# Row-wise tensors of a two-layer decoder in 7 tiles of 128 tokens, not in 8 batches of 112

### Which function is being tuned?

```python
# x (8, 112, 512), ctx (8, 375, 512); LN is _layernorm without weights
x = x + L0_attn(LN(x))         # 16 heads of 32, causal; ctx @ wo.T + bo
x = x + L0_xattn(LN(x), ctx)   # 16 heads; scores clipped to -50..50
                               # delta = rs * (o @ Wo.T + bo), then its own layer norm
x = x + L0_ffn(LN(x))          # below
x = x + L1_attn(LN(x))         # 32 heads, rope, bias, an offset in the softmax; out @ Wo.T
x = x + L1_xattn(LN(x), ctx)   # sigmoid(h @ wg.T) * (softmax attention @ wo.T)
x = x + L1_ffn(LN(x))          # (silu(h @ w_gate.T) * (h @ w_up.T)) @ w_down.T, inner width 2048

def L0_ffn(t):                 # H=512, NH=32, KVH=4, HD=128, E=32, TOPK=8, I=256
    h = rmsnorm(t)
    o = rope_causal_attention(h @ Wq, h @ Wk, h @ Wv)   # 8 query heads share a key head
    t = t + o @ Wo
    h = rmsnorm(t)
    w = top8(sigmoid(h @ Wr) + expert_bias), weights normed to a sum of 1
    return t + sum_e w[e] * (silu(h @ Wg[e]) * (h @ Wu[e])) @ Wd[e] + (silu(h @ Wsg) * (h @ Wsu)) @ Wsd
```

### Which lines change?

Row-wise tensors become `[P, NT, D]` with NT = 7: tile k holds tokens 128 k to 128 k + 127, and tiles cross the batches' borders. Every pass over them has seven instructions over 128 partitions instead of eight over 112; that holds for Norm, its statistics and transposes, the gate's projection, MoE's rows, choice, lists, sums and its shared expert (tiles 5 and 6 in the tail, not batches 5 to 7), and `add_back`. The loads and the store go by tiles.

The heads' outputs still arrive by batch. In `self_attention` and `cross_attention` `oT` becomes a ring of 384 columns (RT). `heads_out` writes batch b to columns from 112 b modulo 384, in two parts for batches 3 and 6. `out_rows` takes tile `at` once batch at + 1 is there, so nothing is projected after batch 0, and tile k follows batch k + 1. Additions, statistics and Norm's rows move one batch later with it.

In `group_attention` `oT_hi` and `oT_lo` hold two tiles, `[P, 2, GQ, P]`. `heads_high` and `heads_low` write batches 1 to 6 in two parts each (`parts_of`). `full_at` lists the tiles that are complete: none at iterations with n % 8 == 1, one at the others from n % 8 == 2, and the last of a group at the next group's first iteration, so 28 in all. The load buffer of the output weights is halved; pieces 2 and 3 of a group are loaded later, and each group's split is divided between its first two iterations.

SBUF addresses keep their places with spare space (`x_spare`), and constants that were made for a batch are made for a tile.

The core of the diff:

```diff
+RT = 3 * P
...
+NT = T // P
+ROWS_AT = SBUF_TOP - 4 * NT * D
+GATE_AT = ROWS_AT - 4 * NT * D
...
+def ring_parts(b):
+
+    at, left = b * S % RT, S
+    while left:
+        now = min(left, RT - at)
+        yield slice(at, at + now), slice(S - left, S - left + now)
+        at, left = (at + now) % RT, left - now
+
...
             if value and heads is None:
-                for b in range(B):
+                for b in range(NT):
                     act.wait_ge(v_mm, b + 1)
-                    act.activation(v_out[:, b, :], g.bank[4 + b % 4][0:S, :], ACT.Sigmoid).then_inc(v_done, 1)
...
             def heads_out(b):
                 dve.wait_ge(pv_done, SG * (b + 1))
                 dve.wait_ge(r_done, b + 1)
-                if b:
-                    dve.wait_ge(y_done, b)
-                dve.tensor_tensor(oT[:, :, :], ps_o[:, 0:KC * S].rearrange("p (c s) -> p c s", c=KC), r_T[:, :, :],
-                                  ALU.mult).then_inc(oT_done, 1)
-
-            def add(b):
-                dve.wait_ge(y_done, b + 1)
+                if (b + 1) * S > RT:
+                    dve.wait_ge(y_done, -(-((b + 1) * S - RT) // P))
+                for to, at in ring_parts(b):
+                    o = dve.tensor_tensor(oT[:, :, to], by_head(ps_o[:, 0:KC * S])[:, :, at], r_T[:, :, at], ALU.mult)
...
-            def out_rows(b):
-                pe.wait_ge(oT_done, b + 1)
+            def out_rows(at):
+                pe.wait_ge(oT_done, at + 2)
                 for k in range(KC):
-                    y = pe.matmul(ps_y[0:S, :], oT[:, k, :], wo[:, k, :], start=(k == 0), stop=(k == KC - 1))
+                    y = pe.matmul(ps_y[:, :], oT[:, k, tile(at % 3)], wo[:, k, :], start=(k == 0), stop=(k == KC - 1))
...
-                if n % SG == SG - 1:
-                    out_rows(n // SG)
+                if n % SG == SG - 1 and n >= SG:
+                    out_rows(n // SG - 1)
...
                 project_part(b + 1, 0, 8)
-                if b:
-                    out_rows(b - 1)
+                if b >= 2:
+                    out_rows(b - 2)
...
                     if c == 1:
-                        if b:
-                            out_rows(b - 1)
+                        if b >= 2:
+                            out_rows(b - 2)
...
-            out_rows(B - 1)
+            out_rows(NT - 1)
...
-        wo_raw = sb("wo_raw", [P, GQ * D])
+        wo_raw = sb("wo_raw", [P, 2 * PIECE])
...
-        oT_hi = sb("oT_hi", [P, 2, 4, S], F32R)
-        oT_lo = sb("oT_lo", [P, 2, 4, S], F32R)
+        oT_hi = sb("oT_hi", [P, 2, GQ, P], F32R)
+        oT_lo = sb("oT_lo", [P, 2, GQ, P], F32R)
...
+        def parts_of(b):
+
+            behind = b * (P - S)
+            if behind:
+                yield b - 1, slice(P - behind, P), slice(0, behind)
+            if behind < S:
+                yield b, slice(0, S - behind), slice(behind, S)
+
+        def full_at(n):
+
+            grp, b = divmod(n, B)
+            if b >= 2:
+                yield grp, b - 2
+            elif b == 0 and grp:
+                yield grp - 1, NT - 1
...
             def load_wo(grp, p):
-                if grp and p == 0:
-                    sp.wait_ge(wol_done, 4 * grp)
-                sp.dma_start(wo_raw[:, piece(p)], wo_dram[grp, :, piece(p)]).then_inc(wo_in, 16)
+                if 4 * grp + p >= 2:
...
-                if i in (3, 5, 7, 9):
+                if i in (3, 5):
                     load_wo(0, i // 2 - 1)
-                if i > UG and i % UG in (2, 4, 6, 8):
-                    load_wo(grp, i % UG // 2 - 1)
+                if grp and i % UG == 1:
+                    load_wo(grp - 1, 2)
+                    load_wo(grp - 1, 3)
+                if grp and i % UG in (6, 8):
+                    load_wo(grp, i % UG // 2 - 3)
+            load_wo(NG - 1, 2)
+            load_wo(NG - 1, 3)
...
-            def output_weights(grp):
-                for p in range(4):
-                    act.wait_ge(wo_in, 16 * (4 * grp + 4))
+            def output_weights(grp, half):
+                for p in (2 * half, 2 * half + 1):
+                    act.wait_ge(wo_in, 16 * (4 * grp + 2 * half + 2))
                     if grp and p < 3:
                         act.wait_ge(wo_free, 3 * grp - 2 + p)
                     elif grp:
-                        act.wait_ge(y_done, B * grp)
-                    act.activation(wo_hi[:, piece(p)], wo_raw[:, piece(p)], ACT.Copy).then_inc(woh_done, 1)
+                        act.wait_ge(y_done, NT * grp)
+                    act.activation(wo_hi[:, piece(p)], wo_raw[:, piece(p % 2)], ACT.Copy).then_inc(woh_done, 1)
 
...
             def heads_high(n, u):
+                grp, b = divmod(n, B)
                 act.wait_ge(pv_done, 2 * n + u + 1)
-                if n:
-                    act.wait_ge(y_done, n)
-                act.activation(oT_hi[:, u], heads(ps_o[u]), ACT.Copy).then_inc(oh_done, 1)
+                if b < NT and NT * grp + b >= 2:
+                    act.wait_ge(y_done, NT * grp + b - 1)
+                for k, to, at in parts_of(b):
+                    o = act.activation(oT_hi[:, (NT * grp + k) % 2, 4 * u:4 * u + 4, to], heads(ps_o[u])[:, :, at], ACT.Copy)
...
-                if n % B == 0:
-                    output_weights(n // B)
+                if n % B < 2:
+                    output_weights(n // B, n % B)
...
             def heads_low(n, u):
+                grp, b = divmod(n, B)
                 dve.wait_ge(oh_done, 2 * n + u + 1)
-                dve.tensor_tensor(oT_lo[:, u], heads(ps_o[u]), oT_hi[:, u].bitcast(F32),
-                                  ALU.subtract).then_inc(ol_done, 1)
+                for k, to, at in parts_of(b):
+                    place = (NT * grp + k) % 2
+                    o = dve.tensor_tensor(oT_lo[:, place, 4 * u:4 * u + 4, to], heads(ps_o[u])[:, :, at],
+                                          oT_hi[:, place, 4 * u:4 * u + 4, to].bitcast(F32), ALU.subtract)
+                o.then_inc(ol_done, 1)
 
...
-            def out_rows(n):
-                grp, b = divmod(n, B)
-                if n >= 2:
-                    pe.wait_ge(add_done, n - 1)
+            def out_rows(grp, k):
+                o = NT * grp + k
+                if o >= 2:
+                    pe.wait_ge(add_done, o - 1)
                 for h in range(GQ):
                     if h % 4 == 0:
-                        pe.wait_ge(ol_done, 2 * n + h // 4 + 1)
-                    if b == 0 and h % 2 == 0:
+                        pe.wait_ge(ol_done, 2 * (B * grp + k + 1) + h // 4 + 1)
+                    if k == 0 and h % 2 == 0:
                         pe.wait_ge(wol_done, 4 * grp + h // 2 + 1)
                     at = slice(h * D, (h + 1) * D)
-                    y = mm3(pe, ps_y[n % 2][0:S, :], oT_hi[:, h // 4, h % 4, :], oT_lo[:, h // 4, h % 4, :],
+                    y = mm3(pe, ps_y[o % 2][:, :], oT_hi[:, o % 2, h, :], oT_lo[:, o % 2, h, :],
                             wo_hi[:, at], wo_lo[:, at], h == 0, h == GQ - 1)
-                    if b == B - 1 and h % 2 and h < GQ - 1:
+                    if k == NT - 1 and h % 2 and h < GQ - 1:
...
                     scores(n + 1)
-                if n:
-                    out_rows(n - 1)
+                for grp, k in full_at(n):
+                    out_rows(grp, k)
                 values(n)
                 query(unit_b(n))
...
-            out_rows(N - 1)
+            out_rows(NG - 1, NT - 1)
...
-            for h in range(B // 2):
-                e.dma_start(into[:, 2 * h:2 * h + 2, :],
-                            sums_dram[i][2 * h * S:2 * (h + 1) * S, :].rearrange("(b s) d -> s b d", b=2)
+            for h in range(LOADS):
+                to = min(2 * h + 2, NT)
+                e.dma_start(into[:, 2 * h:to, :],
+                            sums_dram[i][2 * h * P:to * P, :].rearrange("(b s) d -> s b d", s=P)
...
             rows_of(5)
             rows_of(6)
-            rows_of(7)
             indices()
             add_shared(4)
...
             for b in range(6):
                 add_first(b)
             add_shared(6)
-            for b in range(4):
-                add_last(b)
-            add_shared(7)
             add_first(6)
-            add_first(7)
-            for b in range(4, B):
+            for b in range(NT):
                 add_last(b)
...
+        @block.sync
+        def _(sp):
+            rows = out.rearrange("b s d -> (b s) d")
+            for at, to in ((0, 4), (4, NT)):
+                sp.wait_ge(x_done, to)
+                sp.dma_start(rows[at * P:to * P].rearrange("(k p) d -> p k d", p=P), x[:, at:to, :]).then_inc(stored, 16)
+            sp.wait_ge(stored, 32)
 
```

525 lines of the change are left out of this document (262 added, 263 removed).

### Where does the old version spend its time?

One profiled execution on the slowest core, in us unless ns is written; L12 is line 12 of the kernel. 1 busy time (PEld: TensorE's weight loads), 2 busy tenths in 40 slices (PEclk: granted clock), 3 DMA queues, 4 the chain that ended last, 5 costly groups with the idle time before them and its releaser, 6 DMA issues. The chain is left out here.

```text
span 2398.7 us, 41206 instructions
## 1 busy us (share of the span) xinstructions
PE 2205.9 (92%) x15152; PEld 1588.3 (66%) x15152; DVE 1335.9 (56%) x2413; ACT 927.5 (39%) x1630; POOL 999.3 (42%) x868
## 2 busy tenths in 40 slices
PE   7889999798999999889999998778889999989997
PEld 6658777576888887643333333276667777769997
DVE  4573677647787777553333332576862666653333
ACT  1242222344454544236666665213642332222221
POOL 2343565455556564315666665353533101002220
PEclk9899999799999999989999999888999999979999
DMA  3001010221211110376666888730011001001110
GB/s 125 33 29 73 27 41 2 75 79 45 66 54 58 53 53 10 127 263 157 138 151 142 225 215 239 202 91 34 2 76 44 27 14 53 1 27 53 52 52 31
DMA packets 56911, 194.40 MB, mean 81 GB/s; under 512 B 8260, under 2 KB 8516, under 8 KB 49860
## 3 DMA queue, kind: packets, MB, share of 16 engines
q1 hardware_dynamic: 36660, 147.44, 18.1%
q0 software_dynamic: 17280, 38.94, 8.3%
q10 hardware_dynamic: 2784, 5.51, 0.8%
HBM read 158.70 MB, written 33.16 MB: 80 GB/s over the span
## 5 line engine op out<-in xcount | busy, mean ns | idle before, releaser
L2208 PE MATMUL bank<-m_ring,m_bT 128*64 x576 | 268.3, 609 | 3.5 <-ACT m_upper L1928 3.4
L2210 PE MATMUL bank<-m_upper,m_bT 128*64 128x512 f32 x576 | 268.3, 609 | 0.0
L2126 DVE SCALAR_TENSOR_TENSOR m_prod<-bank,m_slot_rows,m_silu 64x256 f32<-64x256 f32 x144 | 69.6, 483 | 276.8 <-ACT m_silu L1873 159.5
L2208 PEld LDWEIGHTS bank<-m_ring,m_bT 128*64 128x64 f32 x576 | 74.3, 139 | 143.8 <-issue 143.8
L1844 POOL DMA_INDIRECT m_sum<-m_yb,m_idx x72 | 102.9, 1429 | 133.7 <-DVE m_yb L2137 111.1
L944 ACT ACTIVATE y_att_p_rows<-bank,y_att_n_top 112x375 f32<-112x375 f32 x128 | 71.6, 572 | 194.1 <-DVE y_att_n_top L986 194.1
L1928 ACT ACTIVATE m_upper<-m_ring 128x1024 f32 x144 | 143.4, 1045 | 4.2 <-issue 4.1
L2237 PE MATMUL bank<-m_ring,m_aT 128*64 x288 | 135.4, 592 | 0.7 <-DVE m_aT L2143 0.7
L2239 PE MATMUL bank<-m_upper,m_aT 128*64 128x512 f32 x288 | 135.4, 592 | 0.0
L288 PE MATMUL bank<-f_hT_hi,f_w_hi 128*128 128x448 f32 x288 | 110.9, 385 | 12.3 <-DVE f_q L1499 3.5
L941 ACT ACTIVATE x_att_pT<-x_att_s_clip 125x336 f32<-125x336 f32 x128 | 55.3, 485 | 158.8 <-DVE x_att_s_clip L980 158.8
(11 more groups left out here) (477 smaller groups left out, 6319.2 us busy)
## 6 DMA issues: line engine op xcount, KB each, us to landing
m_ring<-in_m_w SPq DMA_DIRECT2D x32, 1536.0 KB
f_raw<-in_f_wq SPq DMA_DIRECT2D x64, 256.0 KB, 2.6
z_raw<-in_z_w SPq DMA_DIRECT2D x7, 1536.0 KB, 6.4
f_att_wo_raw<-in_f_wo SPq DMA_DIRECT2D x16, 512.0 KB, 3.8
m_sum<-m_slot_rows SPq DMA_DIRECT2D x4, 2048.0 KB, 18.2
x_c_raw<-in_ctxT SPq DMA_DIRECT2D x8, 752.0 KB, 8.9
y_c_raw<-in_ctxT SPq DMA_DIRECT2D x8, 752.0 KB, 9.9
a_raw<-in_a_wqk SPq DMA_DIRECT2D x8, 256.0 KB, 2.5
```

Of the source, the lines that this page charges most:

```text
L2208: pe.matmul(ps_gu[u % 2][0:HP, :], bT[:, n % 2, k, 0:HP], ring[:, bass.ds(slot + at, D)], start=(k == 0), stop=(k == KC - 1))
L2210: o = pe.matmul(ps_gu[u % 2][HP:P, :], bT[:, n % 2, k, HP:P], upper[:, n % 2, at:at + D], start=(k == 0), stop=(k == KC - 1))
```

### How long did it take before?

| | us |
|---|---|
| median of 3 runs | 2403.18 (2402.93 to 2406.19) |
| span of the profiled execution | 2398.7 |
| around the span (median less span) | 4.5 |
| TensorE busy | 2205.9 |
| VectorE, GpSimd, ScalarE busy | 1335.9, 999.3, 927.5 |
| bytes moved by DMA | 194 MB |

### What did the forecast say?

TensorE was taken to bound the kernel, busy 2205.9 of 2398.7 us. Terms summing to 26.1 us took the profiled 2398.7 to 2372.6, and with 4.5 around it to 2377; range 2360 to 2390.

### Faster or slower?

New time over old: 0.9884, so faster.

The changed kernel takes 2368.86 us (median, 2365.98 to 2372.64), where the kernel before took 2403.05 beside it: a ratio of 0.9884, with a 95% interval of 0.9861 to 0.9907. The gain is 34.2 us here; 26 were forecast, and 2368.9 lies inside the range of 2360 to 2390. The experiments ran in three groups on three chips, and beside them the kernel before took 2402.4, 2397.0 and 2393.3 us. In the last group the changed kernel had a ratio of 0.9901 (0.9879 to 0.9923), which is some 24 us of gain. The two intervals overlap, so the gain is 1.0 to 1.2%, and its size in us isn't known to better than some 10. One of that kernel's six executions there took 3121 us at a mean granted clock of 0.65, and the ratio leaves it out. The profiled execution has a span of 2364.2 us, so 4.7 us lie around it, as before (4.5).

A forecast was written before the change was run, and what follows sets the result against it.

The forecast's parts named there:

- The common part: Output projections: a group costs the same for 112 or 128 tokens, so eight groups becoming seven removes one group's matmuls.
- what lags on VectorE sets the shortened iteration: Self-attentions: without its group, VectorE sets the iteration and its lag is caught up next; 2.7 us gained in each layer.
- Grouped attention: 28 output groups instead of 32 remove 22.5 us of TensorE work; 6.5 us gained, from −2 to 16.
- what is late next and by how much: Grouped attention: the probabilities' chain has 2.06 us of slack, so at least 3.6 of each group's 5.63 return as waiting.
- the halves: Grouped attention: output weights split two in each of two iterations, first stall shrinking by two splits, 2.4 us alone.
- The second rival: Grouped attention's boundaries become new stalls, so it gains nothing or loses 5 us; 2384 to 2389 us, chance 0.28.
- the 7 us that the prediction worked out by it: Grouped attention: four more halves could meet GpSimd at 1.8 us each; 7 us longer if nothing hid it.
- Parts: Grouped attention: banks read in two parts, 48 more operations each on ScalarE and VectorE; nothing counted, upper bound 7 us.
- The third rival: The parts lengthen every iteration of the grouped attention; 2424 us at 1.0 us a part, chance 0.03.
- from 0 to 4, as the gathers may meet other transfers: MoE's front: one batch less of one-hot rows gives 1.8 us, from 0 to 4 as gathers may meet other transfers.
- The forecast's case: Whole kernel: the time lands between 2368 and 2382 us, chance 0.50.
- the first rival: Grouped attention gains nearly all, 20 of 22.5 us, its waits being only lag; 2363 us, chance 0.15.

The follow-up runs named there:

- the groups alone: Kernel before, with batch 0's output projection cut to one narrow matmul in every attention, VectorE's additions for it left in; 2393.3 us.
- the run with its tail's order changed: Kernel before, with VectorE adding the first six batches' sums ahead of the last shared product in MoE's tail; 2405.8 us.
- on top of the missing groups: Kernel before with batch 0's projection cut to one narrow matmul, plus output weights' buffer halved and split over two iterations; 2384.5 us.
- twice the parts: Changed kernel, with each part of the heads' high and low values in the grouped attention cut in two again; 2370.7 us.
- the cut at 112: Changed kernel, with the loads of MoE's sums each cut in two, partitions 0 to 111 and 112 to 127; 2380.5 us.
- the cut at 64: Changed kernel, with the loads of MoE's sums each cut at partition 64 into two loads of 64 partitions; 2387.5 us.

### Why was the prediction right, and where it wasn't?

**The common part held.** An iteration of layer 0's self-attention without its group takes 6.83 us instead of 9.48: 2.65, with 2.7 counted. The clip cross attention lost 3.5 (3.4 counted), the max one 3.4 (2.7). In the cross attentions these came also with the groups alone, without tiles, so they are the matmuls' own. In layer 0's self-attention they didn't: with VectorE's addition left in, the same iteration took 9.95 us. There the 2.65 needs the row operations gone too, which the prediction had in its sum (VectorE's 8.31 less some 1.3).

**Layer 1's self-attention was wrong in its sign**: −3.5 instead of 2.7. The step that failed is that what lags on VectorE sets the shortened iteration. I treated both layers alike. In layer 1 ScalarE's q halves stood 0.36 us behind already, a wait that I had not read, so nothing of the group was gained; behind the wait of 3.18 the next iteration ran at a mean clock of 0.63, which cost another 2.35. With q's halves ahead of the exponents both went, as the experiment shows. By the loop alone the term is −2.0; some 1.65 more are the last projection's clock, and the kernel before lost that too in the run with its tail's order changed.

**Grouped attention**: 9.9 instead of 6.5. Its first step, what is late next and by how much, was right: the chain of the probabilities, 3.4 us of waits where 3.6 were worked out. The term that was mis-sized is the halves. I set them against the danger of meeting GpSimd and of a late load, and counted little for the queue that they shorten; measured on top of the missing groups they gave 6.2, the groups 6.0, and the parts with the rest of the tiles cost 473.9 − 476.2 = −2.3. The halves weren't run without the missing groups, so how the 12.2 divide between the two hangs on this order. The second rival, a new stall at every border, is so refuted in its price, though TensorE's clock falls at each border, to 0.90 in iterations 2, 10 and 18 and to 0.77 in 26. The kernel before had it too: at iteration 9 or 17 the same kind of wait was followed by 0.90 in one execution and by 1.00 in the next (17.9 and 16.3 us). That a half beside GpSimd takes 3.03 us at most is seen again. (The prediction's two rows for it, at 912 and at 682 us, are of different borders; the split at 681.13 took 3.03 us too.) The halves that moved to the second iteration took 2.09, 1.97, 1.46 and 1.95 us beside GpSimd, against some 1.21 alone, and nowhere are the two iterations of a border longer with them. So the Trainium skill's rule (SBUF — State Buffer, Who interferes with whom) agrees with the durations, and the 7 us that the prediction worked out by it didn't come.

**Parts**: nothing counted, up to 7 as the bound. Fixed costs of 162 and 147 ns stand against 0.17 and 0.14; the ordinary iteration grew from 14.05 to 14.09, as much with twice the parts, so the 0.04 isn't theirs. In the iterations without queries, which VectorE sets, they cost 0.2 each (10.56 to 10.75), and 0.5 with twice the parts (11.07). The third rival is out.

**First Norm**: 2.3 instead of 0.6. One row less was counted; that the loads of `x` land in 4.6 instead of 6.4 us, by the view of DMA issues, wasn't.

**Gate**: 0.8 instead of 2.8, by the two profiles of the table. In the profile after, TensorE had two stretches at 1.2 GHz here instead of one, and the second lies on the gate's matmuls, behind a wait of about 2 us for GpSimd's low half of the gate's weights. The other profiles settle it. The 96 matmuls of the gate in batches took 21.9 us from the first to the last in the two executions without that stretch and 23.5 to 23.6 in three with it, after much the same wait; the 84 in tiles took 20.5 to 20.6 in all nine executions, always with it. Like against like that is 2.9, so the term was right.

**MoE**: the lists gave their 1.8, and it was lost again at once: the first rows landed later behind the first gather, and TensorE waited 4.37 us for them instead of 2.90.

```profile
1045.32 1.08 PE L2381 MATMUL bank<-consts,m_slot_rows 128*128 128x128 f32 x4 [4.37 <-DMA m_slot_rows<-m_rows,m_idx]
```

The step "from 0 to 4, as the gathers may meet other transfers" had that in its range and not in its value. The blocks' 5.1 and 3.6 of the tail's 5.5 weren't in the sum at all. This is the term that was put at nothing. I costed the transfers by bytes, which don't change, and looked at no transfer's duration beside its partitions. In the last blocks the odd sums are loaded on ScalarE's queue while GpSimd's gathers go on, and TensorE waits for gathered rows: 4.91 us at once before, 3.84 after.

**The range and the chances.** The forecast's case was the likeliest, and the time came out 8 us below it, between it and the first rival, but not for that rival's reason. By the second comparison (some 24 us of gain) it would be 2 us above it, so the 8 us aren't sure. The grouped attention (3.4) and MoE's blocks and tail (8.7) came out better, layer 1's self-attention (6.2) worse, and the rest is some 2 us. That the sum came out near is in part luck: errors of 12 us one way and 6 the other stood against each other.

### What carries over to other kernels?

A matmul group that is taken away is worth what TensorE doesn't wait for next, so list every wait at that place, also those of a few tenths, and whatever produces them: an operand that a third engine had ready 0.36 us late turned a gain of 3.45 into a loss of 2.0. Where a stage at 1.2 GHz in one profile ran at 2.4 in the next, compare like with like, iteration by iteration, before a stage's difference is explained. Where work is moved off one engine's busiest iteration, price the queue that it shortens as carefully as the collisions it may meet. And when a layout changes from 112 to 128 partitions, look at the DMAs: here MoE's blocks and tail gave about as much as the grouped attention.

### What did the runs show of the hardware?

A load from DRAM that spans all 128 partitions of SBUF moved its 2 KB packets in 89 to 97 ns each (seven profiles with tiles), one over 112 partitions in 126 to 137 (five with batches, and the cut at 112), two loads over 64 each in 144. Whole rows of 14 KB over 128 partitions took 635 ns a packet and 16 KB over 112 partitions 966, that is 45 and 60 ns for each KB (1792 KB in 7.0 and 10.2 us). Stores to DRAM (`x_spilled`, 10.8 and 10.6 us) didn't differ.

The Trainium skill (SBUF — State Buffer, Door 1: The DMA port swizzle) says that the bandwidth of a DMA depends on how many of SBUF's 16 ports its partitions reach. By its table partitions 0 to 63 reach 8 of them, so for the cut at 64 the direction agrees. Partitions 0 to 111 reach all 16, so the count of ports gives no reason for the loss measured there, a quarter to a third of the rate. No run here shows what causes it.

The granted clock went to 0.63 in the iteration behind a wait of 3.18 us, and to 0.90 in those behind waits of 2.50. A wait alone didn't decide it: in the kernels with batches TensorE waited 1.9 to 2.1 us ahead of the gate's matmuls in five executions, and ran at 1.2 GHz for some 3 us behind it in three of them, not in the other two.
